# Down products of two experts made together, their 64-row parts as half-row products side by side

## The chip, the cores and the metric

The kernel runs on one core of one Trainium2 chip. Its time is the time of one execution on the device in microseconds (us). Shown is the median of three executions, with the lowest and the highest. The profile is a fourth execution, taken by the hardware profiler.

## The reference, cut to what matters

One transformer layer over 1024 tokens of width 512: a cross attention, a latent attention and a mixture of experts, each behind a layer norm and added to the residual. The change touches the experts alone. 64 experts; each token goes to 6 of them, so an expert has 96 tokens on average.

```python
gx = xp[buf_tok]                                   # each expert's tokens, width 512
gu = jnp.einsum('ech,ehi->eci', gx, gate_up_proj)  # 512 -> 2 * 192
g, u = jnp.split(gu, 2, axis=-1)
hid = jax.nn.silu(g) * u                           # 192 hidden features
eo = jnp.einsum('eci,eih->ech', hid, down_proj) * buf_w[..., None]   # 192 -> 512
routed = jnp.zeros((T + 1, h), x.dtype).at[buf_tok.reshape(-1)].add(eo.reshape(-1, h))[:T]
```

## The kernel before

Everything is float32. Five engines each run their own program, and wait for each other by semaphores. The first part (attention, routing, the shared expert) follows one hand-written list of steps, `STEPS`; the change leaves it alone. The second part goes over the 64 experts. The loop runs over groups of R = 8 experts (`i`), with the 8 (`r`) written out; a pair of experts is `q = r // 2`.

For each expert:

- GpSimd (POOL) gathers its tokens' rows into `gx` by an indirect transfer (`gather`, L495; 4 places, so expert e's gather waits until e - 4 is transposed), and later adds the results to a sum in memory by an indirect transfer that accumulates (`add`, L504). Even and odd experts add to two sums, and an `add` waits until that of e - 2 has landed. The order on POOL is gather(e + 6), add(e), gather(e + 7), add(e + 1).
- TensorE (PE) transposes the gathered rows (`turn`, L1100, one expert ahead); ScalarE (ACT) copies them (L605).
- PE makes the gate and up products (`gate_and_up`, L1114: 3 blocks of 64 + 64 features times 4 steps of 128 rows, 12 products). ACT takes silu of the gate (L615), VectorE (DVE) multiplies it by up into `hid_e` (`expert`, L826 and L827).
- PE makes the down product one expert late (`down_product`). The 192 hidden features are one block of 128 rows (L1127) and one of 64 rows. The second block is made as a product of 128 rows too (L1128): the two experts of a pair share one block of 128 weight rows, 64 rows each, and the other expert's half of `hid_e` holds zeros that were written once.
- DVE scales by the routing weight out of PSUM (`output`, L836) into `eo`, one of 4 places.

The weights of a pair lie in `w_pair[q]`, four places. SyncE (SP) loads them in two halves, `load_half` (L397): half 0 holds the even expert's gate, up and down weights, half 1 the odd expert's and the shared 64-row parts. Each half is two transfers. A half is loaded for the next round of 8 experts when the down product of its expert is done (`eo_filled`).

After the last expert, whose result PE spreads over the tokens itself (L1154), SP reads both sums back (L444, L448), DVE adds them and SP stores the output.

A product in float32 is two matmul instructions in the trace, each with its own weight load (PEld).

Of the kernel before, what the change touches and what calls it, by code (L numbers as in the profile page):

```python
# [7 lines left out]
B, SQ, D = 16, 64, 512  # L8
TOK = B * SQ
P = 128  # L10
NT = TOK // P
KD = D // P
# [3 lines left out]
E, TOPK, CAP, FI = 64, 6, 128, 192  # L16
SI = 2 * FI
H3 = FI // 3
R = 8
G = 4  # L20
LEAD = 2
Q = R // 2
WPAIR = 2 * KD * 2 * FI + 3 * D
WEVEN = KD * 2 * FI + D
WPARTS = 2
# [149 lines left out]
def build(nc, x, ctxT, consts, wqT, wkvT, woutT, waT, lnw, mw, qrT, wvbT, woT,  # L175
          gateT, experts_w, sgT, suT, sdT, out):
    fp32, u32 = mybir.dt.float32, mybir.dt.uint32
    ALU, ACT, AX = mybir.AluOpType, mybir.ActivationFunctionType, mybir.AxisListType

    hold = ExitStack()  # L180
    with hold:
# [18 lines left out]
        def take(*shape):  # L200
            n = int(np.prod(shape))
            v = arena[:, used[0]:used[0] + n]
            used[0] += n
            assert used[0] <= ARENA, used
            if len(shape) == 2:
                v = v.rearrange("p (a b) -> p a b", b=shape[1])
            elif len(shape) == 3:
                v = v.rearrange("p (a b c) -> p a b c", b=shape[1], c=shape[2])
            return v
# [39 lines left out]
        used[0] = dead_at_last_tile  # L249
        w_pair = [take(WPAIR), take(WPAIR)]  # L250
        gx, gxT, eo = take(G, D), take(2, D), take(G, D)
        silu_e, hid_e = take(2, 3 * P), take(2, 2 * P)
        idx_w = take(2, E)
        spare = take(E)
        row_of = take(E).bitcast(u32)
# [32 lines left out]
        gu_bank, turn_bank, eo_bank = [s_all[:, k] for k in range(2)], job_bank[0:2], job_bank[2:4]  # L288
# [5 lines left out]
        def sem(name, per=0):  # L294
            s = hold.enter_context(nc.semaphore(name))
            PER[name] = per
            return s, name

        def at(s, i, k):

            return i * PER[s[1]] + k
# [55 lines left out]
        w_loaded = [[sem(f"w_loaded{q}_{half}", 16 * WPARTS) for half in range(2)] for q in range(Q)]  # L357
        gx_loaded = [sem(f"gx_loaded{r}", 16 * R // G) for r in range(G)]
        gx_turned, gxT_copied = sem("gx_turned", R), sem("gxT_copied", R)
        gu_filled, silu_done, hid_ready = sem("gu_filled", R), sem("silu_done", R), sem("hid_ready", R)  # L360
        gx_zeroed = sem("gx_zeroed")
        hid_zeroed = sem("hid_zeroed")
        eo_filled, eo_ready = sem("eo_filled", R), sem("eo_ready", R)
        added = [sem(f"added{k}", 8 * R) for k in range(2)]
        odd_loaded = [sem(f"odd_loaded{h}") for h in range(2)]
        even_loaded = [sem(f"even_loaded{t}") for t in range(NT)]
# [9 lines left out]
        def _(sp):  # L376
# [16 lines left out]
            def load_half(i, q, half):  # L393
                a, b = (0, WEVEN) if half == 0 else (WEVEN, WPAIR)
                for c in range(WPARTS):
                    of = slice(a + c * (b - a) // WPARTS, a + (c + 1) * (b - a) // WPARTS)
                    sp.dma_start(w_pair[q][:, of], experts_w[bass.ds(i * Q + q, 1), :, of].rearrange("o p n -> p (o n)")).then_inc(w_loaded[q][half][0], 16)  # L397
# [35 lines left out]
            with sp.Fori(1, E // R) as i:  # L433
                for q in range(Q):

                    sp.wait_ge(eo_filled[0], i * R + (2 * q + 1 - R))
                    load_half(i, q, 0)
                    sp.wait_ge(eo_filled[0], i * R + (2 * q + 2 - R))
                    load_half(i, q, 1)

            sp.wait_ge(added[1][0], 16 * (E // 2 - 1))
            for h in range(2):
                half = slice(h * NT // 2, (h + 1) * NT // 2)
# [182 lines left out]
        def _(dve):  # L626
# [183 lines left out]
            for kind, name, t in STEPS:  # L810
                step(kind, name, t)

            def hid_of(half, r, blocks):

                n = len(range(3)[blocks])
                return hid_e[half * H3:(half + 1) * H3, r % 2, 0:n * P].rearrange("p (m t) -> p m t", t=P)

            def expert(i, r):
                dve.wait_ge(silu_done[0], at(silu_done, i, r + 1))

                dve.wait_ge(eo_filled[0], i * R + max(r - 1, 0) if type(i) is int and i == 0 else i * R + (r - 1))

                g = silu_e[0:H3, r % 2].rearrange("p (m t) -> p m t", t=P)
                u = gu_bank[r % 2][H3:2 * H3, 0:3 * P].rearrange("p (m t) -> p m t", t=P)
                low, high = (slice(0, 3, 2), slice(1, 2)) if r % 2 == 0 else (slice(0, 1), slice(1, 3))
                nc.vector.tensor_tensor(hid_of(0, r, low), g[:, low], u[:, low], ALU.mult)  # L826
                nc.vector.tensor_tensor(hid_of(1, r, high), g[:, high], u[:, high], ALU.mult).then_inc(hid_ready[0], 1)  # L827

            def output(i, r):
                dve.wait_ge(eo_filled[0], at(eo_filled, i, r + 1))  # L830
                if type(i) is not int or i * R + r >= G:

                    dve.wait_ge(added[r % 2][0], at(added[r % 2], i, 16 * (r // 2 + 1 - G // 2)))
                e = i * R + r
                w = idx_w[:, 1, bass.ds(e, 1)] if type(i) is not int else idx_w[:, 1, e:e + 1]
                nc.vector.tensor_scalar(eo[:, r % G], eo_bank[r % 2][:, :], w, None, ALU.mult).then_inc(eo_ready[0], 1)  # L836

            for k in range(JB):
                dve.wait_ge(copied[k][0], JOBS_IN[k])
            nc.vector.memset(hid_e[H3:2 * H3, 0, P:2 * P], 0.0)  # L840
            nc.vector.memset(hid_e[0:H3, 1, P:2 * P], 0.0).then_inc(hid_zeroed[0], 1)
            for r in range(R):
                expert(0, r)
                if r:
                    output(0, r - 1)

            first, token = small[:, 32:40], idx_w[:, 0, E - 1:E]
            for t in range(NT):
                last = nc.vector.tensor_scalar(first[:, t:t + 1], token, float(-1 - t * P), None, ALU.add)
            last.then_inc(last_known[0], 1)  # L850
            dve.wait_ge(last_known[0], 1)
            for t in range(NT):
                last = nc.vector.tensor_scalar(last_tokens[:, t], cst[:, C_IOTA:C_IOTA + P], first[:, t:t + 1], None, ALU.is_equal)
            last.then_inc(last_known[0], 1)
            with dve.Fori(1, E // R) as i:
                for r in range(R):
                    expert(i, r)
                    output(i - 1, R - 1) if r == 0 else output(i, r - 1)
            output(E // R - 1, R - 1)
            for h in range(2):  # L860
                dve.wait_ge(odd_loaded[h][0], 16)
# [10 lines left out]
        def _(pe):  # L872
            mm = nc.tensor.matmul
# [202 lines left out]
            for kind, name, t in STEPS:  # L1076
                if kind == "S":
                    scores(name, t)
                elif kind == "slots":
# [4 lines left out]
                    for n in range(name * TOPK, (name + 1) * TOPK):  # L1084
                        last = mm(slots_bank[:, 0:P], hot[:, n], pair[:, n].rearrange("p a e -> p (a e)"), start=n == 0, stop=n == NT * TOPK - 1)
# [7 lines left out]
            def turn(i, r):  # L1093

                i, r = i + r // R, r % R
                pe.wait_ge(gx_loaded[r % G][0], at(gx_loaded[r % G], i, 16 * (r // G + 1)))
                if type(i) is not int or i * R + r >= 2:
                    pe.wait_ge(gxT_copied[0], i * R + (r - 1))
                for k in range(KD):
                    last = nc.tensor.transpose(turn_bank[r % 2][:, k * P:(k + 1) * P], gx[:, r % G, k * P:(k + 1) * P], ident)  # L1100
                last.then_inc(gx_turned[0], 1)
# [13 lines left out]
                                  gxT[:, r % 2, k * P:(k + 1) * P], start=k == 0, stop=k == KD - 1)  # L1115
                last.then_inc(gu_filled[0], 1)

            def down_product(i, r):
                if r < 0:
                    i, r = i - 1, r + R  # L1120
                pe.wait_ge(hid_ready[0], at(hid_ready, i, r + 1))
                if type(i) is not int or i * R + r >= 2:
                    pe.wait_ge(eo_ready[0], i * R + (r - 1))
                if r % 2 == 0:
                    pe.wait_ge(w_loaded[r // 2][1][0], at(w_loaded[r // 2][1], i, 16 * WPARTS))
                of = r % 2 * (KD * 2 * FI + D) + KD * 2 * FI
                mm(eo_bank[r % 2][:, :], hid_e[:, r % 2, 0:P], w_pair[r // 2][:, of:of + D], start=True, stop=False)  # L1127
                mm(eo_bank[r % 2][:, :], hid_e[:, r % 2, P:2 * P], w_pair[r // 2][:, WPAIR - D:], start=False, stop=True  # L1128
                   ).then_inc(eo_filled[0], 1)

            def experts(i):

                for r in range(R):
                    if type(i) is not int or i * R + r + 1 < E:
                        turn(i, r + 1)
                    gate_and_up(i, r)
                    if type(i) is not int or i * R + r > 0:
                        down_product(i, r - 1)

            for k in range(JB):  # L1140
                pe.wait_ge(copied[k][0], JOBS_IN[k])
            pe.wait_ge(rows_known[0], 1)
            pe.wait_ge(hid_zeroed[0], 1)
            turn(0, 0)
            experts(0)
            with pe.Fori(1, E // R - 1) as i:
                experts(i)
            experts(E // R - 1)
            down_product(E // R - 1, R - 1)

            pe.wait_ge(last_known[0], 2)
            pe.wait_ge(eo_ready[0], E)
# [66 lines left out]
```

## Time and profile before

| what | value |
|---|---|
| median of 3 runs | 855.58 us (853.53 to 858.57) |
| the profiled execution | 856.76 us |
| its span, first to last instruction | 854.2 us |
| TensorE busy | 811.5 us |
| granted TensorE clock, mean | 0.990 |
| experts, first to last down product | about 518 to 829 us of the span |

The span is what the trace covers; the execution's own time has 2.6 us more around it. Times in the trace are counted from the first instruction. The experts' part is two fifths of the span, and it is the part to read.

### The profile page before, as it was taken

The page shows a single profiled execution, that of the slowest core. Times are in us where ns is not written, and L with a number is a line of the kernel's source. Part 1 is how long each engine was busy: PE and PEld are TensorE (multiplying, and loading weights), DVE is VectorE, ACT ScalarE, POOL GpSimd, SP SyncE. Part 2 cuts the span into 40 slices and gives each one's busy share as a digit, 9 for nine tenths or more (in the row PEclk, how much of TensorE's full clock was granted, in tenths as well). Part 3 has the DMA queues.
Part 4 walks back from the last instruction along what each step waited for, and adds up shares of the span by engine and source line. Part 5 has one row for each costly group of instructions (what it writes and reads, how often), then busy time and mean ns, then how long its engine had stood idle before and what let it go on. Part 6 is the DMA issues. An engine that isn't in the chain of part 4 may idle for free.

```text
span 854.2 us, 15776 instructions
## 1 busy us (share of the span) xinstructions
PE 811.5 (95%) x6176; PEld 576.1 (67%) x6176; DVE 392.1 (46%) x877; ACT 249.3 (29%) x462; POOL 256.2 (30%) x221
## 2 busy tenths in 40 slices
PE   5899999999999999999999999999999999999991
PEld 4667676666766766675754557878778787877860
DVE  2457374764727566363446752243332323323234
ACT  2335244352525426144220301222222222222210
POOL 2201112121121201210003413555555555555530
PEclk9999999999999999999999999999999999999996
DMA  9651000000000000030000608999999999999838
GB/s 340 268 181 43 1 14 2 13 2 13 2 2 14 1 13 2 25 107 1 13 1 25 259 9 323 347 324 318 326 317 322 326 317 319 327 320 329 265 59 285
DMA packets 46918, 131.86 MB, mean 154 GB/s; under 512 B 8690, under 2 KB 10226, under 8 KB 46864
## 3 DMA queue, kind: packets, MB, share of 16 engines
q1 hardware_dynamic: 32672, 106.16, 33.7%
q0 software_dynamic: 14192, 24.94, 13.5%
q8 instruction: 39, 0.64, 0.3%
q14 instruction: 15, 0.12, 0.0%
HBM read 114.53 MB, written 24.90 MB: 163 GB/s over the span
## 4 chain that ended last, share of the span: by engine, by line
PE 90%; DVE 3%; DMA 3%; ACT 2%; issue 1%; SPq 0%; DVEq 0%; POOLq 0%; ACTq 0%
PE s_all L1114 20%; PE job_bank L941 8%; PE job_bank L1019 6%; PE job_bank L1127 6%; PE job_bank L1128 6%; PE job_bank L976 5%; PE job_bank L1024 4%; PE job_bank L917 3%; PE job_bank L912 3%; PE job_bank L1100 3%; PE job_bank L1043 3%; PE job_bank L922 2%; PE job_bank L984 2%; PE s_all L1068 2%; PE job_bank L935 2%; PE job_bank L947 2%
## 5 line engine op out<-in xcount | busy, mean ns | idle before, releaser
L1114 PE MATMUL s_all<-arena 128*128 128x128 f32 x1536 | 183.7, 277 | 0.4 <-ACT arena L605 0.4
L1114 PEld LDWEIGHTS s_all<-arena 128*128 128x128 f32 x1536 | 178.3, 193 | 1.1 <-issue 1.1
L504 POOL DMA_INDIRECT sums<-arena x63 | 99.9, 1585 | 128.2 <-DVE arena L836 102.0
L466 POOL TENSOR_TENSOR arena<-arena,rden 128x512 f32<-128x512 f32 (+1 forms) x40 | 38.3, 956 | 324.4 <-DVE rden L690 324.4
L826 DVE TENSOR_TENSOR arena<-arena,s_all 64x256 f32<-64x256 f32 x64 | 22.8, 356 | 177.3 <-ACT arena L615 177.3
L535 ACT COPY arena<-job_bank 128x512 f32<-128x512 f32 (+3 forms) x146 | 70.9, 502 | 87.7 <-PE job_bank L912 28.2
L495 POOL DMA_INDIRECT arena<-x3n_rows,arena x64 | 67.1, 1049 | 43.2 <-issue 36.0
L605 ACT COPY arena<-job_bank 128x512 f32<-128x512 f32 x64 | 37.4, 585 | 136.9 <-PE job_bank L1100 136.9
L644 DVE COPY arena<-job_bank 128x384 f32<-128x384 f32 (+4 forms) x120 | 67.8, 570 | 18.7 <-PE job_bank L1024 10.0
L615 ACT ACTIVATE arena<-s_all 64x384 f32<-64x384 f32 x64 | 30.9, 483 | 138.0 <-PE s_all L1114 138.0
L941 PE MATMUL job_bank<-arena 128*128 128x512 f32 x160 | 70.6, 596 | 0.0
L836 DVE TENSOR_SCALAR arena<-job_bank,arena 128x512 f32<-128x512 f32 x64 | 48.1, 751 | 38.7 <-PE job_bank L1128 25.8
L1127 PE MATMUL job_bank<-arena 128*128 128x512 f32 x128 | 65.5, 593 | 0.0
L1128 PE MATMUL job_bank<-arena 128*128 128x512 f32 x128 | 65.4, 592 | 0.0
L1019 PEld LDWEIGHTS job_bank<-arena 128*128 128x128 f32 x480 | 56.7, 191 | 9.2 <-issue 8.9
L1019 PE MATMUL job_bank<-arena 128*128 128x128 f32 x480 | 62.6, 280 | 0.0
L941 PEld LDWEIGHTS job_bank<-arena 128*128 128x128 f32 x160 | 29.9, 190 | 37.7 <-issue 37.3
L1100 PEld LDWEIGHTS job_bank<-cst,arena 128*128 128x128 f32 x256 | 31.8, 141 | 34.5 <-issue 34.5
L745 DVE TENSOR_TENSOR x_all<-x_all,job_bank 128x512 f32<-128x512 f32 x16 | 11.0, 687 | 76.5 <-PE job_bank L941 67.2
L545 ACT ACTIVATE arena<-arena 128x512 f32<-128x512 f32 (+1 forms) x40 | 23.5, 588 | 75.6 <-DVE arena L685 75.6
L1128 PEld LDWEIGHTS job_bank<-arena 128*128 128x128 f32 x128 | 24.3, 190 | 30.6 <-issue 30.6
L976 PE MATMUL job_bank<-x3nT,arena 128*128 128x512 f32 x96 | 43.6, 600 | 0.0
(126 smaller groups left out, 1063.3 us busy)
## 6 DMA issues: line engine op xcount, KB each, us to landing
arena<-experts_w SPq DMA_DIRECT2D x64, 640.0 KB, 9.7
arena<-experts_w SPq DMA_DIRECT2D x64, 512.0 KB, 8.6
arena<-mw SPq DMA_DIRECT2D x5, 960.0 KB, 15.7
arena<-woT SPq DMA_DIRECT2D x1, 2560.0 KB, 11.3
sums<-arena SPq DMA_DIRECT2D x8, 256.0 KB, 10.4
x3n_rows<-arena SPq DMA_DIRECT2D x8, 256.0 KB, 2.0
sums<-x_all SPq DMA_DIRECT2D x2, 1024.0 KB, 9.3
arena<-sums SPq DMA_DIRECT2D x2, 1024.0 KB, 6.9
```

Of the source, the lines that this page charges most:

```text
L495: nc.gpsimd.indirect_dma_start(gx[:, e % G], None, x3n_rows, bass.IndirectOffsetOnAxis(row_of[:, e:e + 1], 0), bounds_check=TOK - 1, oob_i ...
L504: nc.gpsimd.indirect_dma_start(sums[e % 2], bass.IndirectOffsetOnAxis(row_of[:, e:e + 1], 0), eo[:, e % G], None, bounds_check=TOK - 1, oo ...
L535: copies(nc.scalar.copy(dst, bank_of(name, t)[:, :] if src is None else src), name, t)
L644: copies(nc.vector.tensor_copy(dst, bank_of(name, t)[:, :] if src is None else src), name, t)
L836: nc.vector.tensor_scalar(eo[:, r % G], eo_bank[r % 2][:, :], w, None, ALU.mult).then_inc(eo_ready[0], 1)
L941: last = mm(bank[:, :], c2T[:, k], WoT[:, k], start=k == 0, stop=k == MH // 2 - 1)
L976: last = mm(bank[:, :], w[:, k, m * P:(m + 1) * P], x3nT[:, k, h * 512:(h + 1) * 512], start=k == 0, stop=k == KD - 1)
L1019: mm(bank[par][:, of], MT[:, m + par, of], klT, start=c == 0, stop=False)
L1100: last = nc.tensor.transpose(turn_bank[r % 2][:, k * P:(k + 1) * P], gx[:, r % G, k * P:(k + 1) * P], ident)
L1114: last = mm(gu_bank[r % 2][:, m * P:(m + 1) * P], w[:, k, m], gxT[:, r % 2, k * P:(k + 1) * P], start=k == 0, stop=k == KD - 1)
L1127: mm(eo_bank[r % 2][:, :], hid_e[:, r % 2, 0:P], w_pair[r // 2][:, of:of + D], start=True, stop=False)
L1128: mm(eo_bank[r % 2][:, :], hid_e[:, r % 2, P:2 * P], w_pair[r // 2][:, WPAIR - D:], start=False, stop=True).then_inc(eo_filled[0], 1)
```

## The change

The down products of the two experts of a pair are made together (`down_products(i, q)`), after the gate and up product of the next pair's even expert. First the two 128-row parts, one after the other, each into its own bank. Then the two 64-row parts: each takes only its own 64 rows of `hid_e` and of the shared weight block (rows 0 to 63 for the even expert, 64 to 127 for the odd), so that they stand on different halves of the array's rows. `hid_e` has four places for four experts in turn, and the zeros are gone. `eo_filled` counts pairs. SP loads both halves of a pair behind one wait. DVE writes the two results of a pair after one another.

```diff
-        silu_e, hid_e = take(2, 3 * P), take(2, 2 * P)
+        silu_e, hid_e = take(2, 3 * P), take(4, 2 * P)
...
-                    sp.wait_ge(eo_filled[0], i * R + (2 * q + 1 - R))
+                    sp.wait_ge(eo_filled[0], i * Q + (q + 1 - Q))
                     load_half(i, q, 0)
-                    sp.wait_ge(eo_filled[0], i * R + (2 * q + 2 - R))
                     load_half(i, q, 1)
...
-            nc.vector.memset(hid_e[H3:2 * H3, 0, P:2 * P], 0.0)
-            nc.vector.memset(hid_e[0:H3, 1, P:2 * P], 0.0).then_inc(hid_zeroed[0], 1)
+            def pairs(i):
+                for r in range(0, R, 2):
+                    expert(i, r)
+                    if r:
+                        output(i, r - 2)
+                        output(i, r - 1)
+                    elif type(i) is not int:
+                        output(i - 1, R - 2)
+                        output(i - 1, R - 1)
+                    expert(i, r + 1)
...
-                mm(eo_bank[r % 2][:, :], hid_e[:, r % 2, 0:P], w_pair[r // 2][:, of:of + D], start=True, stop=False)
-                mm(eo_bank[r % 2][:, :], hid_e[:, r % 2, P:2 * P], w_pair[r // 2][:, WPAIR - D:], start=False, stop=True
-                   ).then_inc(eo_filled[0], 1)
+            def down_products(i, q):
+                pe.wait_ge(w_loaded[q][1][0], at(w_loaded[q][1], i, 16 * WPARTS))
+                pe.wait_ge(hid_ready[0], at(hid_ready, i, 2 * q + 2))
+                if type(i) is not int or i * Q + q >= 1:
+                    pe.wait_ge(eo_ready[0], i * R + 2 * q)
+                for par in range(2):
+                    of = par * WEVEN + KD * 2 * FI
+                    mm(eo_bank[par][:, :], hid_e[:, (2 * q + par) % 4, 0:P], w_pair[q][:, of:of + D], start=True, stop=False)
+                for par in range(2):
+                    rows = slice(par * H3, (par + 1) * H3)
+                    last = mm(eo_bank[par][:, :], hid_e[rows, (2 * q + par) % 4, P:2 * P], w_pair[q][rows, WPAIR - D:], start=False, stop=True)
+                last.then_inc(eo_filled[0], 1)
...
-                    if type(i) is not int or i * R + r > 0:
-                        down_product(i, r - 1)
+                    if r % 2 == 0 and (type(i) is not int or i * R + r > 0):
+                        down_products(i, r // 2 - 1)
```

On TensorE, in the last round of 8 experts, before (L1100 turn, L1114 gate and up, L1127 and L1128 the two parts of a down product):

```order
438 L1100 MATMUL job_bank<-cst,arena 128x128 x4
439 L1114 MATMUL s_all<-arena 128x128 x12
440 L1127 MATMUL job_bank<-arena 128x512
441 L1128 MATMUL job_bank<-arena 128x512
442 L1100 MATMUL job_bank<-cst,arena 128x128 x4
443 L1114 MATMUL s_all<-arena 128x128 x12
444 L1127 MATMUL job_bank<-arena 128x512
445 L1128 MATMUL job_bank<-arena 128x512
```

The same place of the change (L1104 turn, L1118 gate and up, L1131 the 128-row parts, L1134 the 64-row parts):

```order
429 L1104 MATMUL job_bank<-cst,arena 128x128 x4
430 L1118 MATMUL s_all<-arena 128x128 x12
431 L1131 MATMUL job_bank<-arena 128x512 x2
432 L1134 MATMUL job_bank<-arena 128x512 x2
433 L1104 MATMUL job_bank<-cst,arena 128x128 x4
434 L1118 MATMUL s_all<-arena 128x128 x12
435 L1104 MATMUL job_bank<-cst,arena 128x128 x4
436 L1118 MATMUL s_all<-arena 128x128 x12
```

An expert's down product stood behind every gate and up product; now four parts stand behind every second one, and none between the two experts of a pair.

On SyncE, in the loop over rounds, before (1024 columns are half of half 0, 1280 half of half 1):

```order
58 L436 REGISTER_ALU
59 L397 ISA [waits eo_filled]
60 L397 DMA arena<-experts_w 128x1024
61 L397 ISA
62 L397 DMA arena<-experts_w 128x1024
63 L438 REGISTER_ALU
64 L397 ISA [waits eo_filled]
65 L397 DMA arena<-experts_w 128x1280
66 L397 ISA
67 L397 DMA arena<-experts_w 128x1280
```

And of the change:

```order
56 L435 REGISTER_ALU
57 L396 ISA [waits eo_filled]
58 L396 DMA arena<-experts_w 128x1024
59 L396 ISA
60 L396 DMA arena<-experts_w 128x1024
61 L396 ISA
62 L396 DMA arena<-experts_w 128x1280
63 L396 ISA
64 L396 DMA arena<-experts_w 128x1280
```

Four transfers now leave behind one wait for the pair, where two left behind each expert. On POOL nothing moved.

## Rows read from the trace of the kernel before

**Rows 1.** The page, parts 1 to 3: busy time, 40 slices, queues.

```profile
PE 811.5 (95%) x6176; PEld 576.1 (67%) x6176; DVE 392.1 (46%) x877; ACT 249.3 (29%) x462; POOL 256.2 (30%) x221
...
PEclk9999999999999999999999999999999999999996
DMA  9651000000000000030000608999999999999838
...
q0 software_dynamic: 14192, 24.94, 13.5%
```

**Rows 2.** Windows: length, busy us, granted clock, DMA share, GB/s.

```profile
550.00:600.00 50.00, 50.00 (x328) 39.21 (x327) 17.56 (x48) 11.17 (x21) 27.21 (x22) 1.00 1.02 320
750.00:800.00 50.00, 50.00 (x335) 39.76 (x334) 15.39 (x31) 11.27 (x21) 26.52 (x21) 1.00 1.03 325
```

**Rows 3.** Timeline of one expert on TensorE: start us, us, instructions.

```profile
651.75 1.02 PE L1127 MATMUL job_bank<-arena 128*128 128x512 f32 x2
...
652.61 1.02 PE L1128 MATMUL job_bank<-arena 128*128 128x512 f32 x2
...
653.46 0.60 PE L1100 MATMUL job_bank<-cst,arena 128*128 128x128 f32 x4
...
653.90 2.84 PE L1114 MATMUL s_all<-arena 128*128 128x128 f32 x24
...
656.58 1.02 PE L1127 MATMUL job_bank<-arena 128*128 128x512 f32 x2
```

**Rows 4.** Timeline of TensorE in the attention, where L1024 is half-row products.

```profile
306.16 1.60 PE L1019 MATMUL job_bank<-arena 128*128 128x128 f32 x12
307.69 0.94 PE L1024 MATMUL job_bank<-arena 64*128 64x128 f32 x12
308.56 0.65 PE L1059 MATMUL s_all<-arena 128*64 128x256 f32 x4
```

**Rows 5.** Single weight transfers, us to landing, windows from 533.6, 610.9, 765.6, 794, 794.5.

```profile
arena<-experts_w SPq DMA_DIRECT2D x1, 640.0 KB, 12.0
...
arena<-experts_w SPq DMA_DIRECT2D x1, 640.0 KB, 14.6
...
arena<-experts_w SPq DMA_DIRECT2D x1, 640.0 KB, 17.8
...
arena<-experts_w SPq DMA_DIRECT2D x1, 640.0 KB, 6.8
...
arena<-experts_w SPq DMA_DIRECT2D x1, 640.0 KB, 18.3
```

**Rows 6.** Timeline of SP: when the first and the last of these were issued.

```profile
533.80 0.34 SPq L397 DMA_DIRECT2D arena<-experts_w  x1
...
794.55 0.33 SPq L397 DMA_DIRECT2D arena<-experts_w  x1
```

**Rows 7.** Timeline of the last two experts.

```profile
822.72 2.84 PE L1114 MATMUL s_all<-arena 128*128 128x128 f32 x24
...
827.12 1.02 PE L1127 MATMUL job_bank<-arena 128*128 128x512 f32 x2
...
827.51 0.75 DVE L836 TENSOR_SCALAR arena<-job_bank,arena 128x512 f32<-128x512 f32 x1 [0.68 <-PE job_bank L1128]
...
829.02 1.55 POOL L504 DMA_INDIRECT sums<-arena  x1 [2.93 <-DVE arena L836]
```

**Rows 8.** The chain that ended last: start us, us, what.

```profile
829.02 7.34 DMA sums<-arena
```

**Rows 9.** DMA issues from 600 to 700 us: count, us to landing.

```profile
arena<-x3n_rows,arena POOLq DMA_INDIRECT x21, 7.9
sums<-arena POOLq DMA_INDIRECT x21, 8.2
```

**Rows 10.** Waits from 520 to 830 us: us in total, times, longest.

```profile
POOL sums L504 <- DMA sums<-arena: 20.3, 8, 3.4
```

**Rows 11.** Timeline of POOL: an add and the gather behind it.

```profile
650.49 1.59 POOL L504 DMA_INDIRECT sums<-arena  x1 [1.79 <-DVE arena L836]
...
652.38 1.05 POOL L495 DMA_INDIRECT arena<-x3n_rows,arena  x1 [0.30 <-issue]
```

More of the change, by code:

```diff
@@ L361, in build @@
         gx_zeroed = sem("gx_zeroed")
-        hid_zeroed = sem("hid_zeroed")
-        eo_filled, eo_ready = sem("eo_filled", R), sem("eo_ready", R)
+        eo_filled, eo_ready = sem("eo_filled", R // 2), sem("eo_ready", R)
         added = [sem(f"added{k}", 8 * R) for k in range(2)]
@@ L811, in _ @@
                 step(kind, name, t)
-            def hid_of(half, r, blocks):
-                n = len(range(3)[blocks])
-                return hid_e[half * H3:(half + 1) * H3, r % 2, 0:n * P].rearrange("p (m t) -> p m t", t=P)
             def expert(i, r):
                 dve.wait_ge(silu_done[0], at(silu_done, i, r + 1))
-                dve.wait_ge(eo_filled[0], i * R + max(r - 1, 0) if type(i) is int and i == 0 else i * R + (r - 1))
+                if type(i) is not int or r >= 4:
+                    dve.wait_ge(eo_filled[0], i * Q + (r // 2 - 1))
                 g = silu_e[0:H3, r % 2].rearrange("p (m t) -> p m t", t=P)
                 u = gu_bank[r % 2][H3:2 * H3, 0:3 * P].rearrange("p (m t) -> p m t", t=P)
-                low, high = (slice(0, 3, 2), slice(1, 2)) if r % 2 == 0 else (slice(0, 1), slice(1, 3))
-                nc.vector.tensor_tensor(hid_of(0, r, low), g[:, low], u[:, low], ALU.mult)
-                nc.vector.tensor_tensor(hid_of(1, r, high), g[:, high], u[:, high], ALU.mult).then_inc(hid_ready[0], 1)
+                hid = hid_e[:, r % 4].rearrange("p (m t) -> p m t", t=P)
+                if r % 2 == 0:
+                    nc.vector.tensor_tensor(hid[0:H3], g[:, 0:3:2], u[:, 0:3:2], ALU.mult)
+                    nc.vector.tensor_tensor(hid[H3:2 * H3, 0:1], g[:, 1:2], u[:, 1:2], ALU.mult).then_inc(hid_ready[0], 1)
+                else:
+                    nc.vector.tensor_tensor(hid[0:H3, 0:1], g[:, 0:1], u[:, 0:1], ALU.mult)
+                    nc.vector.tensor_tensor(hid[H3:2 * H3], g[:, 1:3], u[:, 1:3], ALU.mult).then_inc(hid_ready[0], 1)
             def output(i, r):
-                dve.wait_ge(eo_filled[0], at(eo_filled, i, r + 1))
+                dve.wait_ge(eo_filled[0], at(eo_filled, i, r // 2 + 1))
                 if type(i) is not int or i * R + r >= G:
@@ L839, in _ @@
                 dve.wait_ge(copied[k][0], JOBS_IN[k])
-            nc.vector.memset(hid_e[H3:2 * H3, 0, P:2 * P], 0.0)
-            nc.vector.memset(hid_e[0:H3, 1, P:2 * P], 0.0).then_inc(hid_zeroed[0], 1)
[L842 to L845, printed above, removed]
+            def pairs(i):
[8 more added lines that the diff above has]
+                    expert(i, r + 1)
+            pairs(0)
             first, token = small[:, 32:40], idx_w[:, 0, E - 1:E]
@@ L855, in _ @@
             with dve.Fori(1, E // R) as i:
-                for r in range(R):
-                    expert(i, r)
-                    output(i - 1, R - 1) if r == 0 else output(i, r - 1)
+                pairs(i)
+            output(E // R - 1, R - 2)
             output(E // R - 1, R - 1)
@@ L1116, in gate_and_up @@
                 last.then_inc(gu_filled[0], 1)
[L1118 to L1126, printed above, removed]
-                mm(eo_bank[r % 2][:, :], hid_e[:, r % 2, 0:P], w_pair[r // 2][:, of:of + D], start=True, stop=False)
-                mm(eo_bank[r % 2][:, :], hid_e[:, r % 2, P:2 * P], w_pair[r // 2][:, WPAIR - D:], start=False, stop=True
-                   ).then_inc(eo_filled[0], 1)
+            def down_products(i, q):
+                if q < 0:
+                    i, q = i - 1, q + Q
+                pe.wait_ge(w_loaded[q][1][0], at(w_loaded[q][1], i, 16 * WPARTS))
[9 more added lines that the diff above has]
+                last.then_inc(eo_filled[0], 1)
             def experts(i):
@@ L1142, in _ @@
             pe.wait_ge(rows_known[0], 1)
-            pe.wait_ge(hid_zeroed[0], 1)
             turn(0, 0)
@@ L1148, in _ @@
             experts(E // R - 1)
-            down_product(E // R - 1, R - 1)
+            down_products(E // R - 1, Q - 1)
             pe.wait_ge(last_known[0], 2)
```

## Prediction

> **What bounds the kernel now.** I read the page first: TensorE is busy 95% of the span, at full clock, and the DMA engines, idle in the middle, stand at nine tenths or more through the experts [rows 1]. The windows of the experts' part say both at once: TensorE busy 50.00 us of 50, DMA share 1.02 and 1.03 [rows 2]. So two resources are full, and the question is which of them would let the other go faster. The timeline gives TensorE's cycle: from one L1127 to the next 4.83 us, made of 0.86 + 0.85 for the two parts of a down product, 0.44 for the turn and 2.68 for gate and up, with no gap [rows 3]. A pair takes 9.67 us, and TensorE waits for nothing.
>
> The DMA issues tell the rest. Of each half of a pair's weights the second transfer is the one that counts. It lands 12.0 us after its issue at 533.80, 14.6 us at 611, 17.8 us at 766 and 18.3 us at 794.55, though it is always issued at the same point of TensorE's cycle [rows 5, 6]. The transfer issued just before the last one lands in 6.8 us, so a part of the transfer work keeps up and another part falls behind. The late part loses 18.3 - 12.0 = 6.3 us in the 27 pairs between ((794.55 - 533.80) / 9.67), 0.23 us a pair: it needs **9.9 us a pair**, more than TensorE's 9.67. It has a queue all the time, so it works without pause. TensorE doesn't feel it only because a pair's weights are asked for three pairs ahead: the last half lands at 794.55 + 18.3 = 812.85, and its user, the last gate and up product, starts at 822.72 [rows 7]. **The reserve left at the end is 9.9 us**, and at the start it was some 16 us.
>
> **The change, part by part.** *Half-row products.* If two run side by side, a pair saves one part of 0.86 us. The attention's L1024 shows whether they do: 12 instructions of 64 rows and 128 columns take 0.87 us to the next line's start, against 1.53 us for the 12 whole-row ones of L1019 [rows 4]. One step of 128 columns is 2.68 / 24 = 0.112 us [rows 3], so 6 steps side by side are 0.67, and 0.20 is lost on going to half rows. L1019 itself follows products of another shape, and takes 1.53 where 12 x 0.112 = 1.34: 0.19 lost on coming back. A pair of experts goes there and back once, 0.39 us. TensorE's pair becomes 9.67 - 0.86 + 0.39 = 9.20 us, and 32 pairs save 15.0 us of TensorE. Bounds: 27.5 (no switch cost) and -12.5 (no overlap at all, the cost alone).
>
> The Trainium skill (TensorEngine Tiling (Array Packing), Key Properties) says that changing the tiling mode drains TensorE. The trace agrees, with some 0.2 us each way. The same page's Row Tiling rule alone, up to twice as fast, would leave out the switches, and the sum would be 27.5 us.
>
> *Zeros and places.* Two memsets go, outside the loop, under 0.4 us, hidden or at most that. Four places of `hid_e` take away a wait of `expert` that was never the last.
>
> *What the weights allow.* The late part of the transfers goes on at 9.9 us a pair whatever TensorE does, since it has a queue already. Faster TensorE only eats the reserve: 0.47 + 0.23 us a pair, 16 us are gone after 23 pairs, and then TensorE waits for weights. So the last gate and up product starts when the last half lands. When? As before, at 812.85, plus what other transfers come ahead of it. Ahead of TensorE's stall stand two more adds than before (before, the add of expert 57 had just landed; now 58 and 59 have). The software queue's share, 13.5% of 854 us, over 64 gathers and 63 adds is 0.91 us each [rows 1], so 1.8 us. Landing 814.65, start 814.9, against 822.72: **7.8 us gained**. The bounds are 15.0 (transfers follow TensorE) and 0 (they lose as much again).
>
> *SP's loads behind one wait.* Half 0 leaves one expert later, about 4.8 us. In the first round the late part has work until 533.80 + 12.0 = 545.8 for the half then issued, 2 to 3 us beyond the next issue, so it hardly starves: 0, at most 2 us once.
>
> *The end.* Before, the down product of 62 covered the wait for expert 63's silu and product. Now nothing does: the down products start 4.40 us after the last gate and up (827.12 - 822.72 [rows 7]), run 1.72 + 0.20 + 0.43 + 0.59 = 2.94 us to the last result, and 0.23 later DVE scales 62: 7.57 us after the start, against 827.51 - 822.72 = 4.79. The add of 62 is on the path that ends last (7.34 us, then both sums are read back [rows 8]), so the end comes **2.8 us later** against that start.
>
> *Queues behind the pair.* POOL's gather of an odd expert (2q + 7) now stands behind the add of 2q, which waits for the whole pair. From the end of the pair's down products: output 0.98, add's start 0.76 later, gather 1.89 after it [rows 7, 11], landing 7.9 [rows 9]: 11.5 us. TensorE needs it after three turns with gate and up (3 x 3.12) and one set of down products (2.97), at 12.3. The margin falls from about 8 us to 0.8. I take nothing, since a late one is paid from the 7 us by which TensorE would be ahead of the weights; without that cover each us late costs half a us a pair.
>
> *Sum*, on the profiled execution: 856.76 - 7.8 + 2.8 = 851.8 us. It lay 1.2 above the median of the runs, so 850.6.
>
> **The rivals.**
> - *The transfers follow TensorE* (0.22): the second transfer's lateness comes from how and when TensorE frees the places. Then 15.0 - 2.8 = 12.2 are gained: 843.4. For it: the first transfer of each half lands in 6.8 us, and bytes needed rise only to 323 x 9.67 / 9.20 = 340 GB/s. Against: the steady growth [rows 5]. The Trainium skill (DMA: Bandwidth & Descriptors, Where 436 GB/s comes from) puts the memory's limit for one core at about 358 GB/s; by that rule alone the transfers would not bind, and the time would be this rival's.
> - *The late part loses more* (0.09): four transfers and two adds in a burst cost it 0.2 us a pair more; 6 us over the experts, 857.
> - *The gather of the odd expert paces TensorE* (0.08): slower. From 7.9 + 0.8 us of landing it stalls TensorE freely running; at 9.6 us a pair takes its old 9.67 (two pairs are 11.5 - 7.9 + landing + 6.1). At 10.6, as after the add waits of up to 3.4 us [rows 10], a pair takes 10.15: 15.5 + 2.8 more, 874. Against: landing stands at 7.9 at a full DMA.
> - *Half-row products don't overlap here* (0.05): 12.5 + 2.8 more, 871. Against: what L1024 shows [rows 4].
> - *Forecast: the weights take over* (0.56), 846 to 856, for its late landing is known to some 4 us.
>
> **How the numbers follow.** Half a per cent, 4.3 us, is about what a measurement of this kernel can tell from no change. Faster than 851.3: 0.28 of the forecast's 0.56 and the first rival's 0.22, 0.50. Same: 0.26 of the forecast and 0.07 of the second rival, 0.33. Slower: 0.02 + 0.02 + 0.08 + 0.05, 0.17. The range 842 to 860 takes in the first two rivals and leaves out the two above 870 and little below.
>
> **What would show it.** In the profile after: 64-row parts starting in pairs a few ns apart, TensorE's pair at 9.2 us early in the experts and 9.9 late, with waits of gate and up for the weights' transfer in the last rounds; last weights landed near 815; PE busy down by the 0.47 us a pair and idle by some 7 us; the last add issued some 9 us after the last gate and up. Wrong if the second transfer's landing time after issue doesn't grow or TensorE never waits for weights (rival one), or if TensorE waits for gathers (L495) at the turn of odd experts.

## The result and the profile after

The changed kernel takes 848.51 us (847.76 to 849.83, 6 runs) against 855.88 for the kernel before, run beside it: a ratio of 0.9913, 95% interval 0.9896 to 0.9931. It is faster by 7.4 us, 0.9%. The prediction of 850.6 us was 2.1 us too high. The profiled execution took 847.99 us, its span 846.2 us, 8.0 less than the 854.2 of before.

The page of the changed kernel, busy time and slices, answers to [rows 1]:

```profile
PE 796.5 (94%) x6176; PEld 559.2 (66%) x6176; DVE 388.8 (46%) x875; ACT 248.4 (29%) x462; POOL 256.3 (30%) x221
...
DMA  9741000000000000030000706999999999999848
```

TensorE is busy for 15.0 us less, and the kernel is 8.0 us shorter. The windows of the changed kernel (columns as in [rows 2]) show where the rest is:

```profile
600.00:650.00 50.00, 50.00 (x341) 37.88 (x339) 14.90 (x32) 11.02 (x21) 29.02 (x22) 1.00 1.03 337
650.00:700.00 50.00, 48.92 (x345) 38.49 (x344) 15.60 (x32) 11.12 (x21) 27.12 (x21) 1.00 1.02 323
700.00:750.00 50.00, 47.91 (x332) 37.06 (x331) 14.46 (x31) 11.30 (x22) 27.60 (x22) 1.00 1.00 329
```

TensorE is full until 650 us, but for one wait of 0.4 us for a gather at 579, and has gaps after it, while the DMA share stays at 1. The clock is full in these stretches. The timeline of TensorE, one pair in the free stretch, answers to [rows 3]:

```profile
656.25 1.88 PE L1131 MATMUL job_bank<-arena 128*128 128x512 f32 x4
658.06 1.13 PE L1134 MATMUL job_bank<-arena 64*128 64x512 f32 x4
659.12 0.66 PE L1104 MATMUL job_bank<-cst,arena 128*128 128x128 f32 x4
659.62 2.84 PE L1118 MATMUL s_all<-arena 128*128 128x128 f32 x24
662.30 0.60 PE L1104 MATMUL job_bank<-cst,arena 128*128 128x128 f32 x4
662.73 2.84 PE L1118 MATMUL s_all<-arena 128*128 128x128 f32 x24
665.41 1.88 PE L1131 MATMUL job_bank<-arena 128*128 128x512 f32 x4
```

From one L1131 to the next it is 9.16 us for a pair, where it was 9.67. The four instructions of L1134 are over in 1.13 us: two and two side by side. The same line near the end, and the gate and up product between:

```profile
799.47 1.88 PE L1131 MATMUL job_bank<-arena 128*128 128x512 f32 x4
...
806.75 2.94 PE L1118 MATMUL s_all<-arena 128*128 128x128 f32 x24 [0.63 <-DMA arena<-experts_w]
...
809.53 1.88 PE L1131 MATMUL job_bank<-arena 128*128 128x512 f32 x4
```

This pair takes 10.06 us, and what ends the idle time is the weights' transfer. Others have no wait and take 9.16; from the L1131 at 665.41 to the one at 809.53 are 15 pairs, 9.61 us each. TensorE stops eight times in them ahead of a gate and up product, for 0.2 to 0.8 us, and each time a half 0 had landed 0.04 to 0.23 us before it goes on. (The waits view puts three of the eight, 2.4 us, to ACT's copy L603. It ends at the same moment, but it is that of the next expert; the one needed had ended 3 us before.) The chain that ended last says the same, by long stretches (start, us, what):

```profile
659.90 21.41 DMA arena<-experts_w
...
708.41 21.34 DMA arena<-experts_w
...
756.22 21.66 DMA arena<-experts_w
...
784.35 22.36 DMA arena<-experts_w
...
821.31 6.70 DMA sums<-arena
```

The transfers themselves, us to landing, for the second transfer of a half 1 issued at 532.31, 605.92 and 786.06, and (512 KB) of the last half 0 at 784.35; to be held against [rows 5, 6]:

```profile
arena<-experts_w SPq DMA_DIRECT2D x1, 640.0 KB, 12.5
...
arena<-experts_w SPq DMA_DIRECT2D x1, 640.0 KB, 20.5
...
arena<-experts_w SPq DMA_DIRECT2D x1, 640.0 KB, 24.9
...
arena<-experts_w SPq DMA_DIRECT2D x1, 512.0 KB, 22.4
```

The last half lands at 811.0, where it was 812.85: SP issues it 8.5 us sooner and it lands 1.9 us sooner. The timeline of the last two experts answers to [rows 7]:

```profile
812.40 2.94 PE L1118 MATMUL s_all<-arena 128*128 128x128 f32 x24
...
816.73 1.96 PE L1131 MATMUL job_bank<-arena 128*128 128x512 f32 x4 [1.38 <-issue]
...
819.79 1.41 DVE L834 TENSOR_SCALAR arena<-job_bank,arena 128x512 f32<-128x512 f32 x2 [3.16 <-PE job_bank L1134]
...
821.31 1.55 POOL L502 DMA_INDIRECT sums<-arena  x1 [3.67 <-DVE arena L834]
```

The last gate and up product starts 10.3 us sooner (812.40 for 822.72), but the add of expert 62 comes 8.91 us after it, where it was 6.30. That add lands in 6.70 us for 7.34, and from there to the end it is 18.2 us for 17.8.

Not all of the 10.3 us come from the pairs. The first gate and up product starts 0.3 us sooner (518.22 for 518.52), and from its start to the next turn it is 2.75 us for 4.38, 1.6 less. The rest, 8.4, is the pairs': 31 of them save 0.51 us each, 15.8, and the waits take back 7.5 (30 pairs from 527.21 to 809.53 take 282.3 us, at 9.16 they would take 274.8). The 1.6 us are a matter of the clock. The first turn, and the stretch from 518.6 to 522 us (columns as in [rows 2]), of the kernel before:

```profile
517.07 1.06 PE L1100 MATMUL job_bank<-cst,arena 128*128 128x128 f32 x8 [1.55 <-DVE arena L841]
...
518.60:522.00 3.40, 3.40 (x18) 3.40 (x19) 0.00 (x0) 0.26 (x1) 1.86 (x2) 0.54 1.00 274
```

and of the changed kernel:

```profile
516.77 1.07 PE L1104 MATMUL job_bank<-cst,arena 128*128 128x128 f32 x8 [1.09 <-DVE x_all L740]
...
518.60:522.00 3.40, 3.40 (x33) 3.40 (x32) 0.21 (x1) 0.83 (x2) 1.56 (x2) 1.00 1.00 274
```

L841 is the second of the two memsets that write the zeros. With them TensorE stood idle for 1.55 us, without them for 1.09, and in the kernel before the granted clock then fell to its lower level (1.2 GHz of 2.4) for 3.4 us. It is so in every profiled execution of this case: the five kernels that write zeros idle 1.55 to 2.02 us there and lose 3.4 us to half clock, the nine that don't idle 1.09 us and lose none. How many of the executions that were only timed have the drop is not recorded; their mean clock is 0.985 to 0.993 for the kernel before.

### The profile page after: what moved, and what is told of

Its sections match the earlier page's. It is cut to its first block, busy times and chain, and to the rows that moved or that the text cites. A ratio compares the mean times of both kernels' runs of the same rounds, so it can differ in the third digit from the quotient of the medians.

```text
span 846.2 us, 15738 instructions
## 1 busy us (share of the span) xinstructions
PE 796.5 (94%) x6176; PEld 559.2 (66%) x6176; DVE 388.8 (46%) x875; ACT 248.4 (29%) x462; POOL 256.3 (30%) x221
## 4 chain that ended last, share of the span: by engine, by line
PE 78%; DMA 14%; DVE 3%; ACT 2%; issue 2%; SPq 1%; POOL 0%; DVEq 0%; POOLq 0%; ACTq 0%
PE s_all L1118 13%; DMA arena<-experts_w 10%; PE job_bank L945 8%; PE job_bank L1023 7%; PE job_bank L980 5%; PE job_bank L1131 5%; PE job_bank L1028 4%; PE job_bank L921 3%; PE job_bank L916 3%; PE job_bank L1047 3%; PE job_bank L1134 3%; PE job_bank L926 2%; PE job_bank L988 2%; PE s_all L1072 2%; PE job_bank L939 2%; PE job_bank L951 2%
## 5 line engine op out<-in xcount | busy, mean ns | idle before, releaser
L1118 PE MATMUL s_all<-arena 128*128 128x128 f32 x1536 | 182.9, 276 | 4.3 <-ACT arena L603 2.8
L1118 PEld LDWEIGHTS s_all<-arena 128*128 128x128 f32 x1536 | 176.5, 192 | 7.3 <-issue 5.0
L603 ACT COPY arena<-job_bank 128x512 f32<-128x512 f32 x64 | 37.4, 586 | 122.0 <-PE job_bank L1104 121.8
L945 PE MATMUL job_bank<-arena 128*128 128x512 f32 x160 | 70.6, 596 | 0.0
L834 DVE TENSOR_SCALAR arena<-job_bank,arena 128x512 f32<-128x512 f32 x64 | 45.1, 746 | 55.2 <-PE job_bank L1134 31.2
L1023 PEld LDWEIGHTS job_bank<-arena 128*128 128x128 f32 x480 | 56.7, 191 | 9.2 <-issue 8.9
L1131 PE MATMUL job_bank<-arena 128*128 128x512 f32 x128 | 60.3, 593 | 1.4 <-issue 1.4
L945 PEld LDWEIGHTS job_bank<-arena 128*128 128x128 f32 x160 | 29.9, 190 | 37.7 <-issue 37.3
L821 DVE TENSOR_TENSOR arena<-arena,s_all 64x256 f32<-64x256 f32 x32 | 13.5, 423 | 85.6 <-ACT arena L613 85.6
L1104 PEld LDWEIGHTS job_bank<-cst,arena 128*128 128x128 f32 x256 | 28.3, 141 | 25.8 <-issue 24.6
L472 POOL TENSOR_TENSOR arena<-arena,cst 128x512 f32<-128x512 f32 x32 | 32.3, 1041 | 37.1 <-ACT arena L533 37.1
L1104 PE MATMUL job_bank<-cst,arena 128*128 128x128 f32 x256 | 40.2, 280 | 1.7 <-DVE x_all L740 1.1
## 6 DMA issues: line engine op xcount, KB each, us to landing
arena<-mw SPq DMA_DIRECT2D x5, 960.0 KB, 15.8
```

Of the source, the lines that this page charges most:

```text
L945: last = mm(bank[:, :], c2T[:, k], WoT[:, k], start=k == 0, stop=k == MH // 2 - 1)
L1023: mm(bank[par][:, of], MT[:, m + par, of], klT, start=c == 0, stop=False)
L1118: last = mm(gu_bank[r % 2][:, m * P:(m + 1) * P], w[:, k, m], gxT[:, r % 2, k * P:(k + 1) * P], start=k == 0, stop=k == KD - 1)
L1131: mm(eo_bank[par][:, :], hid_e[:, (2 * q + par) % 4, 0:P], w_pair[q][:, of:of + D], start=True, stop=False)
```

## The experiments

Two theories stood against each other. Mine: TensorE saves some 15 us, and the weights' transfers, which lose a little on it at every pair, take back what goes beyond their reserve. The rival: TensorE is held by something else: gathers, adds, the pairing or the switch to half rows, and the weights are late only because they are asked for late. The ratio given with each is to the kernel before on the same chip, with its 95% interval. Where a difference is smaller than its interval, the text says so.

**Fewer bytes.** From the second round of 8 experts on, only the first half of the columns of each transfer is loaded; the rest of each place keeps the weights of the round before, so the computation has other weights there.

```diff
-                    of = slice(a + c * (b - a) // WPARTS, a + (c + 1) * (b - a) // WPARTS)
+                    first, n = a + c * (b - a) // WPARTS, (b - a) // WPARTS
+                    of = slice(first, first + (n if type(i) is int else n * 1 // 2))
```

On the kernel before:

> The kernel before, with only half of the columns of each weight transfer loaded from the second round of 8 experts on (the rest of a place keeps the older weights, so the output is another one). My theory, that TensorE's own work paces the kernel before and the transfers only keep up with 10 us in hand: the time stays at 855.9, within 0.5%, and a pair of experts takes 9.67 us. If full DMA engines cost TensorE anything before, it gets faster.

856.94 us, ratio 0.9995 (0.9979 to 1.0011): no change, as expected. Full DMA engines cost the kernel before nothing that shows. On the changed kernel:

> The changed kernel, with the same half of the weight bytes left out. My theory, that the weights' transfers take back part of what TensorE saves: now nothing takes it back, every pair takes 9.16 us, 31 pairs save 0.51 us each (15.8), the end costs 2.6, and the time is some 843, 13 below the kernel before. The rival, that transfers of gathers and adds or the pairing itself hold TensorE: it stays at 848 to 849.

840.86 us, ratio 0.9827 (0.9802 to 0.9852), 16 us under the kernel before. All the saving comes through once the transfers are light. It is 2 more than I expected; the reason is in the part on the prediction below. With 7/8 of the columns instead of 1/2:

> The changed kernel with an eighth of each weight transfer's columns left out from the second round on (another output). Theory: the late part of the transfers needed 9.9 us a pair, of which the weights are some 6.4; an eighth less is 0.8, so 9.1 us a pair, just under TensorE's 9.16: the reserve is hardly used and the time is that of the half-load, 841 to 842. If the wait for weights has to do with when they are asked for and not with their bytes: 848.

841.84 us, ratio 0.982 (0.9795 to 0.9845), beside 848.29 for the changed kernel. Leaving out an eighth of the bytes is enough, as worked out from 9.9 us a pair. The second transfers of half 1, issued at 607.90, 671.89 and 781.84 us, land in

```profile
arena<-experts_w SPq DMA_DIRECT2D x1, 560.0 KB, 9.7
...
arena<-experts_w SPq DMA_DIRECT2D x1, 560.0 KB, 9.0
...
arena<-experts_w SPq DMA_DIRECT2D x1, 560.0 KB, 9.1
```

with no growth.

**Which part is late.** The lines of [rows 5] read as if a half's first transfer were quick (6.8 us) and its second one late (18.3), though both are equal. That is how the profile counts. Both transfers of a half tell of their landing by one semaphore, 16 marks each, and the profile takes the 16th of the 32 marks for the landing of the first. So 6.8 us says that half of the marks were there by then, not that the first transfer was. The packets in the changed kernel's trace say more. At 802 us exactly 128 of the 256 weight rows of the last half 1 were still to be moved, and with them 52 of the 256 rows of the half 0 that was issued ahead of it; from there on no more than 10 weight packets were under way at a time. So half of the work is done with both halves, while the other half is behind with both. This fits eight of the 16 DMA engines being late; the trace doesn't say which.

An expert has some 96 tokens in 128 places, in places 0 to 95, and a gather or an add moves only the filled ones (the 42 of them from 600 to 700 us of the kernel before moved 8.21 MB, 95 rows of 2 KB each). If the DMA engines share out the places, some of them carry more of this than others. So the ranks were dealt over the places, with the weights' bytes untouched:

```diff
+    c[:, C_SLOT:C_SLOT + P] = p[None, :] % 4 * (P // 4) + p[None, :] // 4
...
-                        last = nc.vector.tensor_scalar(hot[:, n], cst[:, C_IOTA:C_IOTA + P], rank_of[:, n:n + 1], None, ALU.is_equal)
+                        last = nc.vector.tensor_scalar(hot[:, n], cst[:, C_SLOT:C_SLOT + P], rank_of[:, n:n + 1], None, ALU.is_equal)
```

> The changed kernel, but an expert's tokens, some 96 of 128 places, no longer fill places 0 to 95: every fourth place (3, 7, 11, ...) is one that stays empty when there are 96. Theory: the late part of the weights' transfers is late because those DMA engines also carry more rows of the gathers and adds; spread evenly, all 16 carry the same, the second transfer lands in under 20 us all along, TensorE waits for weights little or not at all, and the time is 843 to 846. Rival: lateness has nothing to do with which places are filled: 848.5, and the last half lands 25 us after its issue as now.

840.87 us, ratio 0.982 (0.9795 to 0.9844). Another order of the places gives as much as leaving out half of the weight bytes. Once more, beside the changed kernel:

> The changed kernel with tokens spread over the places, once more, beside the changed kernel: 840.9, 0.982 of the kernel before and 7.6 us under the changed kernel.

840.75 us, ratio 0.9824 (0.98 to 0.9848), and

> The changed kernel unchanged, as the measure beside the three that follow on the same chip: 848.5, 0.991 of the kernel before.

848.29 us, ratio 0.9909 (0.9888 to 0.993). The kernel before with spread tokens:

> The kernel before with the same spread of an expert's tokens over the 128 places. Theory: there TensorE paces the experts and the weights had 10 us in hand at the end, so a better balance of the transfers gives nothing: 856.8, within 0.5%, a pair still 9.67 us; the second transfers land some 10 to 12 us after issue with no growth, where they grew to 18.3. If spreading helps by another way (shorter adds at the end, say), it is over 0.5% faster, and part of the 8 us that it gave the changed kernel is not the weights'.

854.54 us, ratio 0.9989 (0.9966 to 1.0013): no change beyond the interval, which leaves room for 3 us at most. So the 7.6 us are in the main the weights', and gained in a kernel that waits for them. The weights' issues from 700 to 800 us (count, KB, median us to landing), first of the kernel before, then of it with spread tokens:

```profile
arena<-experts_w SPq DMA_DIRECT2D x20, 640.0 KB, 12.5
arena<-experts_w SPq DMA_DIRECT2D x20, 512.0 KB, 11.6
```

```profile
arena<-experts_w SPq DMA_DIRECT2D x20, 640.0 KB, 6.6
arena<-experts_w SPq DMA_DIRECT2D x20, 512.0 KB, 6.1
```

And of the changed kernel, then of it with spread tokens, the same stretch:

```profile
arena<-experts_w SPq DMA_DIRECT2D x19, 640.0 KB, 24.5
arena<-experts_w SPq DMA_DIRECT2D x18, 512.0 KB, 14.3
```

```profile
arena<-experts_w SPq DMA_DIRECT2D x18, 640.0 KB, 9.6
arena<-experts_w SPq DMA_DIRECT2D x18, 512.0 KB, 5.9
```

That the filled places decide the lateness is shown, and the packets bear it out: with spread tokens, when 42 rows of the last half 0 were left, at 785 us, 252 of the 256 rows of the last half 1 were too, so no part was ahead. That it works by the engines' share of the rows is what led to the edit and fits it, but no row here names a DMA engine or says which places it moves.

**The pairing alone.** The 64-row parts as whole-row products against zeros, in the changed order:

```diff
-                    rows = slice(par * H3, (par + 1) * H3)
-                    last = mm(eo_bank[par][:, :], hid_e[rows, (2 * q + par) % 4, P:2 * P], w_pair[q][rows, WPAIR - D:], start=False, stop=True)
+                    last = mm(eo_bank[par][:, :], hid_e[:, (2 * q + par) % 4, P:2 * P], w_pair[q][:, WPAIR - D:], start=False, stop=True)
```

> The changed kernel with the 64-row parts made as whole-row products against zeros again (hid_e zeroed once, in four places): the pairing alone. TensorE's pair is again 9.67 us, so no reserve is used up beyond the old rate, and what is left is the longer end: down products of the last pair begin 4.3 us after the last gate and up and now last 3.4 us. Expected 859, 3 us above the kernel before. If the pairing itself gave something, under 855; if bursts of four transfers or late gathers cost, over 862.

859.55 us, ratio 1.0034 (1.0018 to 1.005). The pairing by itself costs 2.7 us, near the 3 expected. The gain is that of the half rows side by side, and of the zeros that they make needless. The burst of four transfers behind one wait costs nothing that shows: all pairs but one take 9.67 us, and the last second transfer, issued at 795.5 us, lands sooner than the 18.3 us of the kernel before [rows 5]:

```profile
arena<-experts_w SPq DMA_DIRECT2D x1, 640.0 KB, 12.8
```

**The half rows alone**, in the old places of the kernel before:

```diff
-                mm(eo_bank[r % 2][:, :], hid_e[:, r % 2, P:2 * P], w_pair[r // 2][:, WPAIR - D:], start=False, stop=True
+                rows = slice(r % 2 * H3, (r % 2 + 1) * H3)
+                mm(eo_bank[r % 2][:, :], hid_e[rows, r % 2, P:2 * P], w_pair[r // 2][rows, WPAIR - D:], start=False, stop=True
```

> The kernel before with the 64-row part of each down product on its own 64 rows, in its old place, nothing beside it: the price of going to half rows and back, by itself. By the changed kernel's pair (9.16 where the overlap alone would give 8.81) it is 0.35 us each time, so each expert takes 5.18 us for 4.83, and the time is 856.8 + 22 = 879. If the price were only that the attention's rows gave, 0.39: 882. If going there and back is free and the 0.35 has another cause: 857.

877.72 us, ratio 1.0247 (1.0215 to 1.0279), 21 us slower. Its timeline of TensorE:

```profile
702.01 1.02 PE L1127 MATMUL job_bank<-arena 128*128 128x512 f32 x2
702.96 1.12 PE L1129 MATMUL job_bank<-arena 64*128 64x512 f32 x2
704.01 0.66 PE L1100 MATMUL job_bank<-cst,arena 128*128 128x128 f32 x4
704.51 2.84 PE L1114 MATMUL s_all<-arena 128*128 128x128 f32 x24
707.19 1.02 PE L1127 MATMUL job_bank<-arena 128*128 128x512 f32 x2
```

An expert takes 5.18 us for the 4.83 of [rows 3]. Step by step: L1127 to L1129 0.95 for 0.86, L1129 to the turn 1.05 for 0.85, the turn 0.50 for 0.44. Going to half rows and back costs 0.09 + 0.20 + 0.06 = 0.35 us. The two half-row instructions of L1129 alone take 1.12 us; the four of L1134 in the changed kernel took 1.13.

**The end.** The last pair's down products one by one again, expert 62's behind the last gate and up product:

```diff
                     gate_and_up(i, r)
+                    if type(i) is int and i * R + r == E - 1:
+                        last_down(0)
...
-            down_products(E // R - 1, Q - 1)
+            last_down(1)
```

> The changed kernel, but the last pair's down products are made one by one as before, expert 62's behind the last gate and up product, where it covers the wait for expert 63. Theory: the add of expert 62, on the path that ends last, comes 2.6 us sooner, and all else stays: 846 for 848.5. If the end is set by something else (the read of the other sum, the store), under 1 us.

846.37 us, ratio 0.9859 (0.982 to 0.9898). Then with spread tokens:

> Both: tokens spread over the places, and the last pair's down products one by one. If the two gains are independent, 840.9 - 2.6 = 838.3, 2.1% below the kernel before. If the spread had already taken the end's cost, 841.

840.91 us, ratio 0.9801 (0.9767 to 0.9835): by the medians not under the 840.87 of spread tokens alone, against my 838.3. The chain that ended last of the two, first spread tokens alone, then with the new end, and the issue of the read of the other sum in the latter:

```profile
816.36 5.69 DMA sums<-arena
```

```profile
813.51 7.81 DMA sums<-arena
```

```profile
814.35 0.38 SPq L443 DMA_DIRECT2D arena<-sums  x1
```

In these traces the add goes out 2.9 us sooner and lands 0.7 sooner, which I put down to the 1 MB read that starts 0.84 us behind it (argued; no run tests it). I took this for the rule and expected little of a second run without the spread:

> The last pair's down products one by one, once more. In the first run of it the add of expert 62 waited for the landing of that of 60 and, with spread tokens, took 2 us longer to land, so nothing was left. Theory now: under 1 us against the changed kernel beside it. If the first guess of 2.6 us was right, 846.

845.57 us, ratio 0.987 (0.985 to 0.9891), 2.7 us under the changed kernel beside it. The first guess of 2.6 came nearer than that expectation. In the first run's trace, again without the spread, the read starts 1.57 us behind the add, and the add lands in 4.88 us (in the second run's 1.41 and 5.02).

```profile
821.37 4.88 DMA sums<-arena
```

```profile
822.94 0.38 SPq L442 DMA_DIRECT2D arena<-sums  x1
```

So both runs without the spread show the gain, each with an interval as wide as the gain itself. Whether it is there with the spread isn't settled: the medians show none, but the interval is 2.9 us either way and holds my 838.3 too, and the two ratios, 0.9801 and 0.982, are 1.6 us apart. Why the add lands so differently, 7.81 and 4.88 us, for 0.7 us of order stays open. The best version run is the changed kernel with spread tokens, 840.8 us, 1.8% below the kernel before.

## Why the prediction was right, and where it was off

*What bounds the kernel* held: TensorE without pause, the weights with 9.9 us in hand. Fewer bytes or a better spread left the kernel before where it was.

*Half-row products*: 9.20 us a pair forecast from the attention's rows, 9.16 found; 0.39 for the switch forecast, 0.35 measured in two ways. The rival that they don't overlap is out.

*What the weights allow*: the mechanism held. TensorE ran free, used up the reserve and then waited for weights; that is the forecast's case, not rival one. The size was off. I put the last gate and up product at 814.9, it came at 812.40. The failed term is the 1.8 us for two more adds ahead of the last half: it landed at 811.0, not 814.65 and even 1.9 sooner than before. 1.0 of the 1.9 was there from the first one on (532.31 + 12.5 = 544.8, for 545.8). "9.9 us a pair whatever TensorE does" held as an average: from 544.8 to 811.0 are 27 pairs, 9.86 us each. It isn't a constant. The first 8 of these pairs, to 605.92 + 20.5 = 626.4, took 10.2 us each, the 19 behind them 9.7, so the reserve was used up sooner than forecast: TensorE's first wait for weights is at 681 us, not 23 pairs after 533.8, at some 745. And the weights that TensorE waited for last were half 0 of the last pair (784.35 + 22.4 = 806.75, the very start of the product of expert 62); the last expert's product then came 5.65 later, when its own half had been there for 1.4. Where the prediction has the first transfer of a half land in 6.8 us, it read half of the marks of two transfers as one landing; its conclusion, that one part keeps up and another falls behind, stands.

*The end*: 2.8 forecast, 8.91 - 6.30 = 2.6 found.

*Zeros and places* was put at 0.4 us at most. In the profiled executions it was worth more: 0.46 us less idle time ahead of the first turn and, with it, no drop of the clock, 1.6 us; 2.1 together. Where TensorE ends up waiting for weights, part of this goes into the waits. In rival one's case all of it counts: its 843.4 would be 841.3, and the light transfers measured 840.9 to 841.8. It would also account for the 2 us by which the half-load was faster than I expected. That the drop comes from the longer idle time is argued from 14 traces; no run changed the idle time alone.

*SP's one wait* cost nothing, as taken. *The gather of the odd expert*: the margin of 0.8 us nearly always held. From 520 to 830 us TensorE's waits for it are

```profile
PEld job_bank L1104 <- DMA arena<-x3n_rows,arena: 1.1, 3, 0.6
...
PE job_bank L1104 <- DMA arena<-x3n_rows,arena: 0.6, 2, 0.4
```

*The Trainium skill's limit* of about 358 GB/s for one core (DMA: Bandwidth & Descriptors, Where 436 GB/s comes from) would have let the transfers follow. The trace doesn't bear it out as the bound: the changed kernel waited for weights at 323 and 329 GB/s, its first 30 us of experts (520 to 550) ran at 371 GB/s, and with spread tokens the kernel took 7.6 us less for the same bytes. The sum over all engines was not what bound it, but the part that was late.

## What to carry to other kernels

When an engine is 100% busy, look at the landing time of the loads that feed it, one by one from first to last: if it grows, the loads are the next bound, and the reserve at the end (landing to use) is about all that a faster engine can win. Then ask whether the late transfers are late by their bytes or by what shares their engines; here dealing the filled rows of the indirect transfers over all partitions was worth as much as the change itself. Where two transfers share a semaphore, the landing given for the first is not its own. And an edit that takes away a short wait can be worth more than the wait, as the granted clock behind it shows here. A price for going to half rows and back, 0.35 us here, makes half rows pay only where at least two products stand side by side.

## What was not expected of the hardware

- Which of the 128 places of an indirect transfer are filled decides how late other queues' transfers land: 96 in a row, and the 640 KB weight transfers of the changed kernel took a median of 24.5 us; every fourth place empty, 9.6 us.
- The late part is one half: of the last 256 weight rows of the changed kernel exactly 128 were still to come when the other 128 had gone ahead of rows issued before them.
- The landing does not grow evenly. In the kernel before it was 12.0 us at 534, 14.6 at 611, 14.4 at 659 and 18.3 at 795. With the pairing alone, at the same 9.67 us a pair, it was 7.9 at 535, 12.3 at 651, 13.1 at 679 and 12.8 at 796. Why it grows in one stretch and not in another stays open.
- Idle for 1.09 us ahead of the experts, TensorE kept its full clock in nine profiled executions; idle for 1.55 to 2.02 us, it ran the next products at half clock for 3.4 us in all five.
